# Three changes to a hybrid sequence block on one core: the causal bound of the decay by a minimum, the long convolution as straight code, and a normalisation moved to ScalarE

### What is the reference?

```python
# mixer: per head, over the tokens of a sequence (angles turn B and C, as rotary embedding)
alpha = jnp.exp(dt_t * A_neg)
beta = (1.0 - lam_t) * dt_t * alpha
gamma = lam_t * dt_t
Bx_t = u_t[:, :, :, None] * Bp_t[:, :, None, :]
h = alpha[:, :, None, None] * h + beta[:, :, None, None] * Bx_prev + gamma[:, :, None, None] * Bx_t
y_t = jnp.einsum('bhpn,bhn->bhp', h, Cp_t)
...
# long convolution with a learned filter k, over the whole sequence, per channel
up = jnp.einsum('bld,de->ble', u, in_w) + in_b
...
vx = v * x1
y = jnp.fft.irfft(jnp.fft.rfft(vx, n=n) * jnp.fft.rfft(k, n=n), n=n)[..., :L]
v = y + vx * filt_bias[None, :, None]
yv = (v * x0).transpose(0, 2, 1)
return jnp.einsum('bld,de->ble', yv, out_w) + out_b
...
# feed-forward: the token is mixed with the one before it
r = jax.nn.sigmoid(jnp.einsum('btc,dc->btd', xr, W_r))
k = jnp.einsum('btc,dc->btd', xk, W_k)
k_act = jnp.square(jax.nn.relu(k))
out = r * jnp.einsum('btc,dc->btd', k_act, W_v)
...
x = x + mixer(_layernorm(x))
x = x + ffn(_layernorm(x))
x = x + long_convolution(_layernorm(x))
x = x + ffn(_layernorm(x))
return x
```

### What does the change do?

1. Decay (mixer). The mask matmul and its constants go. `bound` holds 1e38 where the later token stands second, 1 on the diagonal and 0 elsewhere; ScalarE scales it by the head's diagonal weight into `own`, and VectorE takes the minimum of the exponential and `own` (`cut_decay`), in place of GpSimd's addition. TensorE's program of this stage is written out in full; the other engines keep their loops.
2. Convolution. All loops are written out, with constants in place of register values. SyncE issues the loads of the signals and the stores of the results, which ScalarE did. TensorE turns two pairs over, convolves both and turns both back; `sig` and `ys` have four buffers in place of two.
3. Last stage. `normalise` is done by ScalarE as scale and shift, for which GpSimd makes the shift; VectorE did it by a subtraction and a product.

```diff
-            g_.affine_select(out=t["mask"][:, :], in_=t["mask"][:, :], compare_op=ALU.is_ge, fill=0.0,
-                             base=0, pattern=[[-1, 128]], channel_multiplier=1)
             pool.drain()
-            g_.tensor_copy(t["ident_b"][:, :], t["ident"][:, :])
+            g_.tensor_tensor(t["bound"][:, :], t["upto"][:, :], t["ident"][:, :], ALU.subtract)
+            pool.drain()
+            g_.tensor_scalar(t["bound"][:, :], t["bound"][:, :], BEYOND, None, ALU.mult)
+            pool.drain()
+            g_.tensor_tensor(t["bound"][:, :], t["bound"][:, :], t["ident"][:, :], ALU.add)
...
-            v_.tensor_tensor(col(P_RHO), as3(arr["gam"][:, :]), as3(arr["e1"][:, :]), ALU.mult)
+            v_.scalar_tensor_tensor(out=col(P_RHO), in0=as3(arr["gam"][:, :]), scalar=TINY, in1=as3(arr["e1"][:, :]), op0=ALU.max, op1=ALU.mult)
...
+        if unrolled:
+            for n in range(QUADS + 2):
+                one(n, n % 2)
+            return
...
-                mm(p_arg[:, :], after_r[:, :], steps[1][:, :], start=False, stop=False)
-                mm(p_arg[:, :], ident_b[:, :], mask[:, :].unsqueeze(1).broadcast_to([128, GROUP, TOK]),
-                   start=False, stop=True).then_inc(s["logs"], 1)
+                mm(p_arg[:, :], after_r[:, :], steps[1][:, :], start=False, stop=True).then_inc(s["logs"], 1)
...
+            rounds(pe, body, unrolled=True)
...
-            def own_diagonal(i, w, g):
+            def own_bounds(i, w, g):
 
                 wait_loaded(act, "load_par", w)
                 wait_for(act, f"own{g}", i - 1)
                 for h in range(GROUP):
-                    last = s_.activation(own[g][:, h * TOK:(h + 1) * TOK], ident[:, :], ACT.Identity,
+                    last = s_.activation(own[g][:, h * TOK:(h + 1) * TOK], bound[:, :], ACT.Identity,
                                          scale=par[w.p][:, w.q, P_RHO + g * GROUP + h:P_RHO + g * GROUP + h + 1])
                 last.then_inc(s["diagonal"], 1)
...
-            def add_own(i, w, g):
-                wait_for(pool, f"diagonal{g}", i)
-                wait_for(pool, f"exp{g}", i)
-                g_.tensor_tensor(decay[g][:, :], decay[g][:, :], own[g][:, :], ALU.add).then_inc(s["own"], 1)
...
+            def cut_decay(i, w, g):
+
+                wait_for(dve, f"diagonal{g}", i)
+                wait_for(dve, f"exp{g}", i)
+                v_.tensor_tensor(decay[g][:, :], decay[g][:, :], own[g][:, :], ALU.min).then_inc(s["own"], 1)
...
+                    tile(q, 1, cut_decay, 1)
...
+                    tile(q, 0, cut_decay, 0)
...
-    sig = [sb(f"sig{p}", [128, BATCH, 1 + LAGS64]) for p in range(2)]
+    sig = [sb(f"sig{p}", [128, BATCH, 1 + LAGS64]) for p in range(4)]
...
-    ys = [sb(f"ys{p}", [H, 2, 2, TILES]) for p in range(2)]
+    ys = [sb(f"ys{p}", [H, 2, 2, TILES]) for p in range(4)]
...
+            def fill(n):
+                slot = n % SLOTS
+                wait(sp, conv_ready, n - SLOTS + 1)
+                for c in range(2):
+                    src = taps[(2 * n + c) * ROW + H:(2 * n + c + 1) * ROW]
+                    sp.dma_start(toep[slot][c * H:c * H + QTR, :], bass.AP(src.tensor, src.offset, [[1, QTR], [1, SEQ + QTR]])).then_inc(toep_in[slot], 16)
+
+            def fetch(m):
+                wait(sp, yv_ready, U * (m - Q + 1))
+                sp.dma_start(vt[m % Q][:, :, :], rows("vxT_dram", m)).then_inc(quad_in[m % Q], 16)
+                sp.dma_start(x0t[m % Q][:, :, :], rows("x0T_dram", m)).then_inc(quad_in[m % Q], 16)
+
+            def store(m):
+                wait(sp, yv_ready, U * (m + 1))
+                sp.dma_start(rows("yT_dram", m), yv[m % Q][:, :, :]).then_inc(yv_out[m % Q], 16)
+
             sp.dma_start(skip[:, :], t["filt_bias"].partition_broadcast(128)).then_inc(skip_in, 16)
-
-            def fill(it, place):
-                n = BODY * it + place
-                slot, free = place % SLOTS, at(n - SLOTS + 1)
-                offs = [at((2 * n + c) * ROW + H) for c in range(2)]
-                wait(sp, conv_ready, free)
-                for c in range(2):
-                    src = taps[bass.ds(offs[c], ROW - H)]
-                    rows = bass.AP(src.tensor, src.offset, [[1, QTR], [1, SEQ + QTR]])
-                    sp.dma_start(toep[slot][c * H:c * H + QTR, :], rows).then_inc(toep_in[slot], 16)
-            for place in range(BODY):
-                fill(0, place)
-            with sp.Fori(1, ITERS) as it:
-                for place in range(BODY):
-                    fill(it, place)
+            fill(0)
+            fetch(0)
+            for n in range(1, SLOTS):
+                fill(n)
+                if n < Q:
+                    fetch(n)
+            for n in range(SLOTS, PAIRS + 2 * (Q + 1)):
+                if n < PAIRS:
+                    fill(n)
+                m = n // 2 - (Q + 1)
+                if n % 2 == 0 and m >= 0:
+                    store(m)
+                    if m + Q < QUADS:
+                        fetch(m + Q)
+            for p in range(Q):
+                sp.wait_ge(yv_out[p], 16 * QUADS // Q)
...
-                wait(act, conv_ready, n - 1)
+                wait(act, conv_ready, n - 3)
                 for c in range(2):
                     for h in range(2):
-                        last = nc.scalar.copy(sig[p][c * H:(c + 1) * H, :, 1 + h::2],
+                        last = nc.scalar.copy(sig[n % 4][c * H:(c + 1) * H, :, 1 + h::2],
...
-            def body(it, first=False, last=False):
-                for place in range(BODY):
-                    n = BODY * it + place
-                    copy_signal(n, place % 2)
-                    if not (last and place + AHEAD >= BODY):
-                        copy_upper(act, "act", nc.scalar.copy, it, place + AHEAD)
-                    if not (first and place == 0):
-                        copy_odd_sums(n - 1, (place - 1) % 2)
-                    q = place // 2
-                    if place % 2 == 1 and not (first and q == 0):
-
-                        off, off_next, done = at((Q * it + q - 1) * QUAD), at((Q * it + q + Q - 1) * QUAD), at((Q * it + q) * U)
-                        slot = (q - 1) % Q
-                        store(off, slot, done)
-                        if not (last and q > 0):
-                            fetch(off_next, slot, done)
-            for q in range(Q):
-                fetch(q * QUAD, q, 0)
-            for place in range(AHEAD):
-                copy_upper(act, "act", nc.scalar.copy, 0, place)
-            body(0, first=True)
-            with act.Fori(1, ITERS - 1) as it:
-                body(it)
-            body(ITERS - 1, last=True)
-            copy_odd_sums(PAIRS - 1, 1)
-            store((Q * ITERS - 1) * QUAD, Q - 1, DIM)
-            for p in range(Q):
-                act.wait_ge(yv_out[p], 16 * ITERS)
+            for n in range(AHEAD):
+                copy_upper(act, "act", nc.scalar.copy, n)
+            for n in range(PAIRS):
+                copy_signal(n, n % 2)
+                if n + AHEAD < PAIRS:
+                    copy_upper(act, "act", nc.scalar.copy, n + AHEAD)
+                if n > 0:
+                    copy_odd_sums(n - 1, (n - 1) % 2)
+            copy_odd_sums(PAIRS - 1, (PAIRS - 1) % 2)
...
-            def body(it, first=False):
-                for place in range(BODY):
-                    nxt = (it, place + 1) if place + 1 < BODY else (it + 1, 0)
-                    prev = (it, place - 1) if place else (it - 1, BODY - 1)
-                    if not (first == "last" and place == BODY - 1):
-                        signal_over(*nxt)
-                    convolve(it, place)
-                    if not (first is True and place == 0):
-                        back_over(*prev)
-            signal_over(0, 0)
-            body(0, first=True)
-            with pe.Fori(1, ITERS - 1) as it:
-                body(it)
-            body(ITERS - 1, first="last")
-            back_over(ITERS - 1, BODY - 1)
+            signal_over(0)
+            signal_over(1)
+            for n in range(0, PAIRS, 2):
+                if n + 2 < PAIRS:
+                    signal_over(n + 2)
+                    signal_over(n + 3)
+                convolve(n)
+                convolve(n + 1)
+                if n > 0:
+                    back_over(n - 1)
+                back_over(n)
+            back_over(PAIRS - 1)
...
-                wait(dve, back_ready, n - 1)
+                wait(dve, back_ready, n - 3)
                 for c in range(2):
-                    last = v_.tensor_tensor(ys[p][:, c, :, :], p_y[p][c][0:H, 0:2 * TILES].rearrange("p (t h) -> p h t", h=2),
+                    last = v_.tensor_tensor(ys[n % 4][:, c, :, :], p_y[p][c][0:H, 0:2 * TILES].rearrange("p (t h) -> p h t", h=2),
...
-            def body(it, first=False, last=False):
-                for place in range(BODY):
-                    n = BODY * it + place
-                    if not (last and place + AHEAD >= BODY):
```

(107 more changed lines are left out.)

17 lines of the change are left out of this document (3 added, 14 removed).

### What did one profiled run look like?

How to read it: one execution, slowest core, us unless ns; L and a number is a source line. 1 busy time by engine, 2 the same in 40 slices (tenths; PEclk the granted TensorE clock), 3 DMA queues, 4 the chain that set the end, 5 groups by cost and what they waited for, 6 DMA issues and landing times. The chain is left out here.

```text
span 5030.1 us, 118987 instructions
## 1 busy us (share of the span) xinstructions
PE 4415.2 (88%) x40180; PEld 3573.1 (71%) x40180; DVE 3076.4 (61%) x6634; ACT 2076.3 (41%) x4921; POOL 2557.7 (51%) x3276
## 2 busy tenths in 40 slices
PE   5259999899999999999999999999668888889999
PEld 4037777777777777777777777777556777768887
DVE  8545665566656665666566665666444545459998
ACT  3123444444434444444434443444344555543333
POOL 3047666666666666676666666766200000005555
PEclk9569999999999999999999999999888999989999
DMA  8120111111111111111111111111065555543332
GB/s 265 67 78 27 40 35 43 40 41 35 44 34 39 40 35 42 39 40 35 43 40 41 35 44 34 37 40 32 28 163 138 147 148 145 142 109 97 99 100 91
DMA packets 369520, 348.52 MB, mean 69 GB/s; under 512 B 24665, under 2 KB 342937, under 8 KB 359833
## 3 DMA queue, kind: packets, MB, share of 16 engines
q1 hardware_dynamic: 250652, 273.54, 18.2%
q10 hardware_dynamic: 118272, 67.12, 5.0%
HBM read 231.91 MB, written 108.66 MB: 68 GB/s over the span
## 5 line engine op out<-in xcount | busy, mean ns | idle before, releaser
L744 PE MATMUL bank<-w_bc,xnT 128*128 128x512 f32 x3072 | 823.8, 410 | 85.1 <-POOL xnT L1068 40.3
L744 PEld LDWEIGHTS bank<-w_bc,xnT 128*128 128x128 f32 x3072 | 559.6, 189 | 223.0 <-issue 77.2
L949 ACT COPY turned_t<-bank 128x512 f32<-128x512 f32 x512 | 299.5, 585 | 959.8 <-PE bank L769 959.7
L1194 DVE TENSOR_TENSOR rot<-bank,par 128x512 f32<-128x512 f32 x512 | 353.2, 690 | 460.2 <-POOL turned_c L1085 245.4
L1498 PE MATMUL p_yc<-sig,toep 64*64 64x256 f32 (+14 forms) x16384 | 577.6, 293 | 57.0 <-issue 42.9
L1498 PEld LDWEIGHTS p_yc<-sig,toep 64*64 64x64 f32 x16384 | 502.0, 138 | 149.8 <-issue 106.5
L1076 POOL TENSOR_TENSOR steps<-upto,par 128x512 fp32r<-128x512 f32 x512 | 521.9, 1041 | 0.0
L1663 POOL MEMSET xT<- 128x258 f32 x1 | 0.3, 313 | 855.3 <-POOLq L1376 855.3
L1068 POOL TENSOR_TENSOR xnT<-xnT_raw,xnT 128x256 fp32r<-128x256 f32 x128 | 101.5, 793 | 542.9 <-ACT xnT L928 542.9
L1195 DVE TENSOR_TENSOR rot<-bank,par 128x512 f32<-128x512 f32 x512 | 348.5, 681 | 0.0
L1085 POOL TENSOR_TENSOR turned_b<-rot 128x512 f32<-128x512 f32 x256 | 326.1, 1274 | 41.9 <-DVE rot L1195 41.5
(11 more groups left out here) (258 smaller groups left out, 9780.6 us busy)
## 6 DMA issues: line engine op xcount, KB each, us to landing
toep<-taps_dram SPq DMA_DIRECT2D x256, 260.0 KB, 4.2
el<-el_dram SPq DMA_DIRECT2D x256, 128.0 KB, 3.1
xg<-arg_x SPq DMA_DIRECT2D x32, 512.0 KB, 4.7
xnT_dram<-xt_g ACTq DMA_DIRECT2D x32, 512.0 KB, 3.9
xnT_raw<-xnT_dram SPq DMA_DIRECT2D x128, 128.0 KB, 2.9
x_quad<-arg_x SPq DMA_DIRECT2D x32, 512.0 KB, 4.3
x_dram<-x_quad SPq DMA_DIRECT2D x32, 512.0 KB, 3.2
x0T_dram<-conv SPq DMA_DIRECT2D x32, 512.0 KB, 2.8
```

Of the source, the lines that this page charges most:

```text
L744: last = mm(p_bc[c][:, :], xnT[w.q % 2][p][:, k, :], w_bc[q][:, k, c * 1024 + g * W4:c * 1024 + (g + 1) * W4], start=(n == 0), stop=(n == ...
L949: s_.copy(turned_t[g][c][:, :], p_tr[:, :]).then_inc(s[f"copy_{BC[c]}"], 1)
L1194: v_.tensor_tensor(heads(rot1[c][:, :]), heads(p_bc[c][:, :]), cos, ALU.mult)
```

### How fast was the old version?

| | us |
|---|---|
| median of three runs | 5024.38 |
| lowest and highest | 5023.03, 5030.68 |
| the profiled execution, its own time | 5031.85 |
| its span | 5030.1 |

### Did it help?

The kernel now needs 3.0% less time.

The changed kernel takes 4874.35 us (median of four runs, 4871.35 to 4882.07), beside 5025.49 us of the kernel before in the same comparison: ratio 0.970, 95% interval 0.9683 to 0.9717. Forecast were 4752 us, and 4670 to 4860 as the range. The kernel became faster by 151 us where 273 us were forecast.

The account below looks back on a forecast made before the run. The prediction took TensorE to be near its limit in two of three successive stages, mixer and last stage, with the convolution losing time to loops and waits: 5024 - 95 - 170 - 8 = 4751 us; predicted 4752, range 4670 to 4860 us.

Parts of the forecast that it names:

- the 200 us to be had in the convolution: Convolution: up to 128 x 1.5 = 200 us lost to loop turns, waits between engines and the lower clock that follows.
- the 170 forecast: Convolution: 170 us taken back without loops, with transfers off ScalarE and four buffers.
- the mixer's 95 us: Mixer: mask matmul gone and TensorE's idle time shrunk, together -95 us.
- 61 us off TensorE for the mask matmul: Mixer: the mask matmul goes 256 times at 0.24 us each, so 61 us come off TensorE.
- 175 us of minima: Mixer: VectorE gains 256 minima, estimated at 685 ns each, 175 us, which its idle time can hold.
- the further 35 us: Mixer: TensorE's idle 184 us shrinks by perhaps 35 us, with GpSimd's steps earlier and no loop turned by TensorE.
- The forecast's own rival: Straight code's fetches slow every convolution pair; VectorE's minimum lengthens the rotation chain; ends near 5080 us; chance of slower 0.04.
- the last stage, 24 us in place of 8: Last stage: `normalise` moves from VectorE to ScalarE, but TensorE is already busy over 95%, so only -8 us.

### Why was the prediction wrong?

**What made the kernel faster.** The convolution: it fell from 833.9 to 715.6 us, 118 of the span's 160 us. With only its loops written out in the kernel before, it took 756.0 us, so the loop turns with their stalls of up to 5.0 us are worth 78 us. Four buffers and SyncE's transfers (and three semaphore increments a pair less on TensorE) together are worth another 82 us, seen between that run and one in which the changed kernel's pairs went one after the other (674.1 us). These parts were not run apart; in the run with only the loops written out, 33 us of TensorE's waits end right behind a signal's copy that ScalarE had put off for its transfers. The two-pair order takes 42 us back. The Trainium skill says in "Runtime: NRT & Kernel Launch", section "Instruction fetch mechanics", that a taken branch out of the fetched pages forces a fetch before execution can go on; the traces agree in so far as TensorE's waits of up to 5.0 us ahead of the turning over (47.9 us in 12 times) fell to 3.1 us in 2 times when the loops were gone.

**Right: the 200 us to be had in the convolution.** The forecast read a clean pair of 5.0 us against a mean of 6.56 us. With one pair after the other the changed kernel's stage is 160 us shorter than before and repeats at 5.0 us. The change as it was made brought 118 us of the 170 forecast.

**Wrong: that the order of two pairs costs nothing.** The forecast's sum has no term for it. The order makes TensorE turn two signals over back to back, and in most groups the second waits up to 0.5 us until ScalarE has emptied the bank that it needs, so the best two pairs last 10.4 us in place of 10.0; it stalls more elsewhere too, and the granted clock was 0.98 where it was 1.00 without it. The same kernel with the pairs one after the other took 4825.91 us in place of 4874.35 us. That alone would have brought the time into the forecast range, with the mixer still wrong.

**Wrong, and the largest miss: the mixer's 95 us.** The forecast took 61 us off TensorE for the mask matmul, and let VectorE's idle time swallow 175 us of minima. The mixer ended 11 us earlier in all. The first half was nearly right: with a matmul of that size put back the mixer ended 49 us later and the kernel took 4927.26 us. The second half failed: with the minimum over 8 of 512 columns the mixer ended 45 us earlier and the kernel took 4834.33 us. So 49 us gained on TensorE stand against 45 us that the minima cost, on an engine that is busy 65% of the stage (1864 of 2850 us). Of the further 35 us that were to come from GpSimd's relief and TensorE's straight code hardly anything is seen: even with the short minimum the mixer ended only 56 us earlier than before, 49 of them the matmul's. TensorE's wait for GpSimd's steps went only from 40.5 to 31.7 us, and all its idle time in a quad (four tiles) rose from 6.70 to 7.04 us.

**A term that the forecast left out: the clock in the mixer.** The table splits a quad of TensorE's time, in us, the mean of 20 quads in the middle of the mixer.

| kernel | quad | idle | busy | of it at half clock |
|---|---|---|---|---|
| before | 102.41 | 6.70 | 95.71 | 4.11 |
| changed | 102.40 | 7.04 | 95.36 | 6.45 |
| changed, a matmul of the mask's size back | 104.09 | 6.83 | 97.27 | 7.14 |
| changed, minimum over 8 columns | 100.89 | 6.14 | 94.75 | 5.82 |

A matmul of the projection into the convolution takes 396 ns in the median and up to 792 ns, so half of the last column is an estimate of what the clock costs: 2.1 us before and 3.2 us after. By that estimate the change took 1.5 us of matmul work off a quad and got 1.2 us of clock and 0.3 us of idle time for it. With the short minimum 0.9 us of idle time, 0.3 us of clock and 0.3 us of matmul time go again. The busy time at half clock stays above that of the kernel before even then (5.82 against 4.11 us), so the minimum's length is not all of the reason; the rest is open.

**What sets TensorE's stall in the mixer.** Once per quad TensorE stands still for most of these 7 us, at the turn from one quad to the next, where VectorE has the residual and moments of the first feed-forward layer beside the next tile's rotations. VectorE's loop turn is not the limit: written out it cut TensorE's wait for the rotations from 51 to 11 us, another wait grew by 52 us, and the kernel took 4874.25 us as before. The forecast's own rival, that the minimum lengthens the chain of rotations, did not show either: with the short minimum the wait for the rotations was 50.9 us where it had been 51.4, against 36.6 us in the kernel before. The minimum moved later in VectorE's order gave 4876.20 us, but with a new wait of 34.6 us for another of VectorE's steps, so that run does not settle what its place costs. That the minimum costs by adding to VectorE's work between TensorE's products and outputs fits all of this, but no run shows which of its eight places per quad does it.

**A theory that fell.** The quad lasted 102.41 us before and 102.40 us after, with TensorE at half clock for 5.1 us and 6.8 us of it. That looked like a period held by the clock. The runs with the matmul back and with the short minimum gave 104.09 and 100.89 us: the period is not held, and the equality was a chance balance. The Trainium skill, "TensorE: Matmul & The Clock Gate", section "Terms", puts the penalty of time at half clock at one half of that time, here an estimated 0.9 us per quad for the 1.7 us more; no run here changes the clock alone.

**Wrong in size: the last stage, 24 us in place of 8.** TensorE's 95% busy was taken for its limit, but its weight loads waited for VectorE. From 4520 to 5000 us of the kernel before VectorE was busy 438.58 of 480 us and its listed waits came to 6.3 us, the largest of them:

```profile
DVE out L1821 <- issue: 4.8, 29, 0.2
```

TensorE's weight loads waited for VectorE's `x_k` in the same stretch, and less so from 4390 to 4860 us of the changed kernel:

```profile
PEld bank L1757 <- DVE x_k L1809: 36.2, 87, 0.7
...
PEld bank L1743 <- DVE x_k L1789: 12.6, 45, 0.8
```

That is 0.30 us a tile before and 0.10 us after. With `normalise` on ScalarE a tile takes 3.757 us in place of 3.955, and 128 x 0.198 us are 25 us; six kernels with this stage as changed had a tile of 3.74 to 3.76 us, and the two with the old stage 3.96 and 3.99 us.

### What carries over to other kernels?

An engine's share of busy time does not say what work put on it costs: 134 us of minima taken off an engine that is 65% busy shortened the stage by 45 us, a third of their length, where the forecast had counted nothing. When several changes go in together and the sum is near zero, put each back alone before a common cause is sought, and split the period into idle time, busy time and busy time at half clock: here +49 and -45 us looked like a fixed period. And work grouped to save switches has to be priced by what its second half waits for, such as a bank that must first be emptied.

### What did the runs show of the hardware?

Moving a step of 719 ns off VectorE shortened a tile of the last stage by 198 ns only. The instruction that stood ahead of it in VectorE's order took over part of its length. Groups of the last stage before, from 4520 to 5000 us:

```profile
L1801 DVE TENSOR_SCALAR xn<-x,mean_var,rstd 128x256 f32<-128x256 f32 x122 | 87.7, 719 | 0.7 <-POOL rstd L1679 0.7
...
L1821 DVE SCALAR_TENSOR_TENSOR out<-gated,x 128x256 f32<-128x256 f32 x119 | 53.3, 448 | 12.2 <-issue 4.8
```

and after, from 4390 to 4850 us, where L1801 is the same `out`:

```profile
L1801 DVE SCALAR_TENSOR_TENSOR out<-gated,x 128x256 f32<-128x256 f32 x122 | 96.2, 789 | 12.5 <-issue 5.0
```

The step that moved had itself been between 400 and 957 ns long. `out` grew from 448 to 789 ns with the same operands. In the timeline it now starts beside GpSimd's addition of the bias and ends behind it:

```profile
4702.65 0.73 POOL L1649 TENSOR_TENSOR x<-x,out_b 128x256 f32<-128x256 f32 x1
...
4702.80 0.86 DVE L1801 SCALAR_TENSOR_TENSOR out<-gated,x 128x256 f32<-128x256 f32 x1
```

Where it overlapped neither GpSimd step it took 426 ns (3 times of 128 in each kernel). The Trainium skill, "SBUF — State Buffer", section "Who interferes with whom", says that a VectorE operation with both inputs in SBUF contends with GpSimd's reads; `out` has both inputs there, and the longer times beside GpSimd agree.
